# Reordering TensorE's work in the middle steps of a two-layer graph kernel: reset gate first, then messages, distances and supports, then the transforms back

**Profile.** How to read it: one execution, slowest core, us unless ns; L and a number is a source line. 1 busy time by engine, 2 the same in 40 slices (tenths; PEclk the granted TensorE clock), 3 DMA queues, 4 the chain that set the end, 5 groups by cost and what they waited for, 6 DMA issues and landing times.

```text
span 274.6 us, 4249 instructions; the slowest of 8 cores (271.3 to 274.6 us)
## 1 busy us (share of the span) xinstructions
PE 261.2 (95%) x1520; PEld 228.7 (83%) x1520; DVE 198.8 (72%) x440; ACT 148.2 (54%) x266; POOL 86.7 (32%) x95
## 2 busy tenths in 40 slices
PE   7778999999999999999999999999999999999972
PEld 7677999998888888887888888888888888888971
DVE  0785777765356856955875878786979959998884
ACT  1445878776437843636756444647243753333363
POOL 1344677711476626010000026100083100390420
PEclk9999999999999999999999999999999999999999
DMA  6885355101877634266310041120400300003202
GB/s 126 225 177 132 75 162 158 51 0 29 250 250 230 192 104 159 85 179 167 103 55 0 0 153 50 31 75 2 134 19 2 115 0 0 4 1 115 79 0 76
DMA packets 18697, 25.84 MB, mean 94 GB/s; under 512 B 2036, under 2 KB 11892, under 8 KB 18676
## 3 DMA queue, kind: packets, MB, share of 16 engines
q1 hardware_dynamic: 18532, 25.44, 32.4%
q10 hardware_dynamic: 144, 0.13, 0.1%
HBM read 19.27 MB, written 6.29 MB: 93 GB/s over the span
## 4 chain that ended last, share of the span: by engine, by line
PE 72%; DVE 9%; DMA 8%; ACT 4%; issue 2%; SPq 2%; POOL 1%; DVEq 0%; ACTq 0%; POOLq 0%
PE gl_gate L1557 25%; PE gl_work L1557 14%; PE gl_gate L1579 10%; PE gl_work L482 5%; DMA tr_x<-xT 4%; PE gl_work L496 4%; PE gl_work L1579 3%; PE gl_gate L482 2%; DMA gl_spectra_in<-products_f 2%; PE gl_gate L463 2%; DMA x<-xT 2%; PE gl_work L1653 1%; PE gl_work L463 1%; DMA products_f<-yf_out 1%; PE gl_work L1666 1%
## 5 line engine op out<-in xcount | busy, mean ns | idle before, releaser
L922 POOL TENSOR_TENSOR gl_rstd<-gl_moments,gl_eps 128x4 f32<-128x4 f32 x3 | 1.7, 557 | 81.9 <-DVE gl_moments L1410 81.9
L753 POOL TENSOR_TENSOR hf_low<-spectra,hf_high 128x512 fp32r<-128x512 f32 x14 | 19.3, 1384 | 21.7 <-ACT hf_high L943 21.6
L323 POOL TENSOR_TENSOR tr_taps_low<-tr_taps,tr_taps_high 128x512 fp32r<-128x512 f32 (+1 forms) x11 | 17.1, 1558 | 13.8 <-DVE tr_taps_high L423 13.8
L379 DVE TENSOR_TENSOR taps_spectrum_low<-gl_work,taps_spectrum_high 128x448 fp32r<-128x448 f32 x24 | 14.9, 622 | 6.1 <-ACT taps_spectrum_high L343 6.0
L943 ACT ACTIVATE hf_high<-spectra 128x512 fp32r<-128x512 f32 x14 | 8.8, 631 | 17.5 <-PE gl_gate L1579 17.4
L1557 PE MATMUL gl_gate<-x_high,w_hh_high 128*128 128x512 f32 (+1 forms) x46 | 17.9, 389 | 0.0
L1557 PE MATMUL gl_gate<-gl_nmp_high,w_ih_high 128*128 128x512 f32 (+1 forms) x46 | 17.8, 386 | 0.0
L1557 PE MATMUL gl_gate<-x_low,w_hh_high 128*128 128x512 f32 (+1 forms) x46 | 17.6, 382 | 0.0
L1557 PE MATMUL gl_gate<-x_high,w_hh_low 128*128 128x512 f32 (+1 forms) x46 | 17.5, 381 | 0.0
L1557 PE MATMUL gl_gate<-gl_nmp_high,w_ih_low 128*128 128x512 f32 (+1 forms) x46 | 17.5, 380 | 0.0
L1557 PE MATMUL gl_gate<-gl_nmp_low,w_ih_high 128*128 128x512 f32 (+1 forms) x46 | 17.5, 380 | 0.0
(11 more groups left out here) (338 smaller groups left out, 890.4 us busy)
## 6 DMA issues: line engine op xcount, KB each, us to landing
products_f<-yf_out SPq DMA_DIRECT2D x16, 256.0 KB, 2.4
gl_spectra_in<-products_f SPq DMA_DIRECT2D x6, 512.0 KB, 4.0
tr_taps<-taps SPq DMA_DIRECT2D x7, 384.0 KB, 4.7
tr_taps<-taps SPq DMA_DIRECT2D x8, 256.0 KB, 3.7
tr_x<-xT SPq DMA_DIRECT2D x8, 256.0 KB, 4.4
x<-xT SPq DMA_DIRECT2D x4, 512.0 KB, 4.7
w_ih_raw<-w_ihT SPq DMA_DIRECT2D x4, 384.0 KB, 3.4
out<-gl_res SPq DMA_DIRECT2D x3, 512.0 KB, 3.0
```

Of the source, the lines that this page charges most:

```text
L323: pool.tensor_tensor(taps_low_in[q % 2][:, cut], taps_in[q % 2][:, cut], taps_high_in[:, cut].bitcast(F32), ALU.subtract).then_inc(s_il, 1)
L379: dve.tensor_tensor(weights_of(1, g), transformed(g), weights_of(0, g).bitcast(F32), ALU.subtract).then_inc(s_tl, 1)
L753: engine.tensor_tensor(hf[f % 2][1], spectra[:, :, 2 * f:2 * f + 2, :], hf[f % 2][0].bitcast(F32), ALU.subtract).then_inc(done, 1)
```

**Old kernel.**

| what | value |
|---|---|
| time, median of 3 runs (lowest, highest) | 276.41 us (276.35, 277.04) |
| the profiled execution's own time | 276.36 us |
| its span, slowest core | 274.6 us |
| spans of all cores | 271.3 to 274.6 us |
| granted TensorE clock, mean of each core | 0.993 to 1.000 |
| TensorE busy (matmul) | 261.2 us, 95% of the span |
| VectorE, ScalarE, GpSimd busy | 198.8, 148.2, 86.7 us |
| chain that ended last | PE 72%, DVE 9%, DMA 8%, ACT 4% |

**Reference program.**

```python
# layer 0, per graph: x (128 x 256)
h      = relu(bn1(conv1(x^T)))                       # 1x1
h      = bn2(conv2(h))                               # 17 taps along the nodes
x_conv = relu(h + x^T)^T
s      = x @ w_se.T + b_se                           # 3 numbers per node
dist   = |s_n|^2 + |s_m|^2 - 2 s_n.s_m               # "distances"
A      = exp(-dist) * mask                           # the kernel uses adj as mask
msg    = relu(x @ w_msg.T + b_msg)                   # "messages"
x_nmp  = A @ msg                                     # "neighbour sums"
gi     = concat([x_conv, x_nmp]) @ w_ih.T + b_ih
gh     = x @ w_hh.T + b_hh
r, z   = sigmoid(gi_r + gh_r), sigmoid(gi_z + gh_z)  # reset and update gates
n      = tanh(gi_n + r * gh_n)
x      = layernorm(x + (1 - z) * n + z * x)
# layer 1
support = x @ weight                                 # "supports"
x       = layernorm(x + adj @ support + bias)
```

**Change tried.** In `step` on TensorE, the second half of the reset gate (`gate_r(1)`) moves ahead of the messages of the next group. The distances of the next group and the supports of the group before move from between the two halves of the transform back to right behind the messages, ahead of the first half. Steps 0 and 3 and the steps after them keep their order. The lists of ScalarE, VectorE, GpSimd and the DMA queue are not touched.

```diff
                 if now:
                     gate_in(0)
                     gate_z(0)
-                if ahead and g >= 1:
-                    message(g + 1)
                 if now and not ahead:
                     supports()
                 if now:
                     gate_r(1)
+                if ahead and g >= 1:
+                    message(g + 1)
+                    distances(g + 1)
+                if behind and ahead:
+                    supports()
                 if now and not ahead:
 
                     pe.wait_ge(S["x2"], GB * g)
...
                     else:
                         pe.wait_ge(S["z_tanh"], 1)
                     transform_back(g + 1, 0)
-                if ahead and g >= 1:
-                    distances(g + 1)
-                if behind and ahead:
-                    supports()
                 if ahead:
                     if g == 0:
                         pe.wait_ge(S["r_tanh"], KT)
                     transform_back(g + 1, 1)
```

**After the run.** The kernel now needs 3.3% more time.

| what | before | after |
|---|---|---|
| time, median | 276.38 us (276.31 to 277.04) | 286.02 us (284.82 to 289.21) |
| ratio, with its 95% interval | | 1.033 (1.028 to 1.038) |
| the profiled execution's own time | 276.36 us | 289.21 us |
| its span, slowest core | 274.6 us | 287.4 us |
| spans of all cores | 271.3 to 274.6 us | 281.3 to 287.4 us |

The change is slower by 3.3%, which is 9.1 us of 276.4; the medians of the table lie 9.6 us apart. The ratios leave out two executions that took over 1.5% longer than the fastest of their kernel: the profiled one of the changed kernel (289.21 us) and one of 301.00 us in the last experiment.

What follows compares the result with a forecast made beforehand. TensorE was taken to set the time, with only 0.2 us to give back. Two waits of 3.1 us, plus 0.2 for stored results, minus 0.2, gave +6.2 us: 282.6 us, range 281.0 to 284.2.

Steps and rivals of the forecast that it cites:

- What bounds the kernel: Where the change acts, TensorE sets the time; from 130 us to the end it idles only 1.7 us.
- the 0.2 us before the messages: TensorE idle time before one middle step's messages, the most the change can give back: 0.2 us.
- Which wait the new order opens: Before the second transform back, TensorE waits for the spectra's low part: node copy 0.60, rounding 1.05, subtraction 1.23 us.
- The size of the wait: TensorE idles about 3.1 us in each middle step; stored results may add 0.2 us in the second.
- What follows shifts together and has no idle TensorE time: Behind the wait, hidden gate, adjacency and neighbour sums shift together, with no idle TensorE time to absorb it.
- the gate's move as harmless: In the middle steps, moved supports hide only the message sums, 2 x 0.68 us, for which TensorE did not wait before.

Runs made afterwards that it cites:

- the last experiment: Against the changed kernel, ScalarE rounds the spectra's second half right behind the messages and VectorE subtracts it ahead of the blend; 280.67 us, ratio 1.010.

**Why the prediction was wrong: the wait was right, what follows a wait was left out.**

**Main cause.** The change made the kernel 3.3% slower, 9.1 us. About 6.2 us are two waits of TensorE, 2.95 and 3.25 us, before the second half of the transform back in each middle step. The other 3 us are matmuls that run at half the clock behind these waits. The forecast had the first part, 282.6 us with a range up to 284.2 us, and nothing of the second.

**What bounds the kernel: right.** The prediction said that TensorE has no idle time to lose in the middle steps, only 0.2 us. The trace after shows that the 0.2 us before the messages went and every other wait stayed as it was. These 0.2 us stood on core 0; six of the eight cores had no such wait, so taking them off the sum was worth nothing there.

**Which wait the new order opens: right.** The second half of the transform needs spectra that ScalarE rounds only after it has copied the first half's nodes; the supports and distances had hidden this chain. After, the chain measures 0.60, 1.05 and 1.22 us as before, and TensorE stands beside it. With ScalarE and VectorE made to prepare the spectra before that copy, and TensorE's order as changed, the wait vanished and the ratio fell from 1.033 to 1.010; the rest is mostly a new wait of 1.9 us, for the supports' low part, that this other order opens. So the wait for the spectra is shown to be the cause, not only seen beside the loss.

**The size of the wait: right within 0.2 us.** 3.1 us a step were forecast, and 0.2 us more in the second for the results that VectorE stores first: 2.95 and 3.25 us were measured. Counted by how far the next matmul moves, it is 3.1 and 3.4 us.

**"What follows shifts together and has no idle TensorE time": the step that failed.** It took all matmuls behind the wait at their old rate. In the changed kernel, on five of eight cores after the first wait and on all eight after the second, the granted clock fell to half and matmuls of 512 columns started 0.43 us apart instead of 0.23 us. The Trainium skill, "TensorE: Matmul & The Clock Gate", Part 1, names 1.2 and 2.4 GHz as the two states of the clock gate, and gives 426.7 ns between such starts at the lower level. The trace agrees on the lower level (0.43 us); the page's 215.7 ns for the upper level is shorter than the 0.227 us of this kernel, and here the measured one counts. A long fall costs a core 2.8 us, a shorter one 1.3 to 1.6 us: with the supports and distances moved alone, cores needed 41.6 us from one wait to the next where the clock held, and about 43.1 or 44.5 us behind a short or a long fall. Counted afterwards, a long fall is 13 starts at 0.20 us more. The middle steps of the profile before could not show it, as their longest wait is 0.4 us. Its first stage gave a hint: on core 2 TensorE waited 1.76 us for a load up to 10.80 us, and the granted clock was 0.50 from 12 to 14 us:

```profile
12.00:14.00 2.00, 2.00 (x7) 1.80 (x6) 1.97 (x4) 0.77 (x2) 1.27 (x1) 0.50 0.61 201
```

**That the clock carries the rest is shown.** With 13 useless matmuls put into each wait, the clock stayed at 1.00 on all cores from 150 to 250 us and the loss shrank from 9.1 to 6.3 us, although the second half of the transform started no earlier. 6.3 us is, within its interval, what the prediction had for the wait. From the second half of the transform in step 0 to TensorE's last matmuls all eight cores then took 134.9 us, 6.5 more than the 128.4 before; without the 13 matmuls it was 136.5 to 140.4 us, by how long each core's clock was low. Nothing is left for loads or other engines.

**Why the loss differs from core to core.** The time is that of the slowest of eight cores, and whether the clock falls, and for how long, differs between cores and between executions: with only the supports and distances moved, the spans of one execution ran from 279.8 to 285.1 us, the longest on a core at a mean clock of 0.974 and the shortest on one at 0.990. The time at half clock is not all: the cores also reach the middle steps at different times, before the change within 2.8 us of each other (137.1 to 139.9 us at the second half of the transform in step 0), and with only the reset gate moved the slowest core was the latest one there, with its clock at 1.00 through both middle steps. The spread of the times also grew, from 0.7 us before to 2.0 us after, even without the slowest execution.

**A thing the prediction did not see.** It took the gate's move as harmless, since the moved supports hide the message sums. True for both moves together; but with the second half of the reset gate moved alone the kernel measured a ratio of 1.027, as much as 7.5 us. The messages then end 4.1 us later in the step, and VectorE, released by them, reaches the spectra too late (waits of 1.4 us for the message sums in each step, and 0.3 and 2.6 us for the spectra). The two moves together do not add up (1.027 and 1.036 alone, 1.033 together). The likely reason, read from the lists and not tested by itself: each alone already pays for nearly the same stretch, VectorE's and ScalarE's work between the messages and the second half of the transform, which TensorE must cover with something.

**What stays open.** Why one core's clock falls after a given wait and another's does not was not settled; the runs show only that waits of 1.5 to 3.25 us were followed by a fall on some cores and not on others. Open too is where 0.8 us come from that the kernel with the earlier spectra still loses beyond its waits.

**What to carry to other kernels.**

Before work is moved on a saturated TensorE, ask what other engines do underneath it: two halves of a job with a chain of copies and roundings between them need as much independent work between them as the chain is long, here about 3.1 us of it. Price a new wait of TensorE as the wait and a possible stretch at half clock behind it, here nothing to 2.8 us for a wait of 2.95 us, and give the range the room for it when the slowest of several cores counts. Where the wait cannot be removed, useless matmuls in it can win the second part back; removing it by an earlier place in the other engines' lists is worth more (ratios of 1.023 and 1.010 against 1.033).

**What the runs showed of the hardware.**

- Waits of TensorE of 2.95 us, between stretches of nearly unbroken matmuls, were followed by half the clock on five of eight cores in the first middle step, with the change and with the supports and distances moved alone; with the spectra prepared earlier, one core of eight had a mean clock of 0.90 in the 17 us around a wait of 1.5 us.
- With the supports and distances moved alone, one core went on at half the clock until about 184.7 us, though it had matmuls without a gap from 178.5 us on. On others the half-clock stretch was shorter, or absent, after a wait of the same length.
- Matmuls whose results nobody reads kept the clock at 1.00 on all eight cores and won 2.8 us of 276.4.
